# Routed tiles of two 64-slot parts, with the second part's expert weights copied one tile ahead by ScalarE

## The diff under test

A tile of 128 slots now consists of two parts of 64, and each part has an expert of its own. So 4096 / 64 + 15 = 79 parts in 40 tiles hold any routing. PE runs both layers with two matmuls in place of one: the first part's 64 stationary columns at column 0 of the array with weights addressed by the register, the second part's at column 64 with weights read from fixed buffers (`w13_second`, `w2_second`). ACT fills these two buffers of each kind, the first layer's for tile t+1 and the second layer's for tile t in step t, from the expert's weights at an address in a register. `w13_second` lies in the first 512 columns of `xnT`, and `hidT_parts` moves there too. The ring of gathered tiles has three places, not four. The routing arithmetic ranks slots by parts.

```diff
-NT = B * P * TOPK // P + E - 1
+PARTS = 2
+PW = P // PARTS
+NT = -(-(B * P * TOPK // PW + E - 1) // PARTS)
...
-RING = 4
+RING = 3
+FLOOR_PART = 0.5 - 0.5 / PW
...
-        tile_expert = sb("tile_expert", [P, NT], I32)
+        part_expert = sb("part_expert", [P, NT * PARTS], I32)
+        w2_second = sb("w2_second", [P, 2, D])
...
-        hidT_parts = nc.alloc_sbuf_tensor_at("hidT_parts", [P, 2, 2, MACRO], F32R, offset=gathered_at)
+        xnT_later = nc.alloc_sbuf_tensor_at("xnT_later", [P, DC, B * P], F32R, offset=xnT_at)
+        hidT_parts = xnT_later[:, :, 0:MACRO].rearrange("p (i w) n -> p i w n", i=2)
+
+        w13_second = [xnT[:, :, u * 2 * I:(u + 1) * 2 * I] for u in range(2)]
...
+                    need(pe, second_w13, t)
                     for c in range(DC):
-                        mm = pe.matmul(bank[4 + v][:, 0:2 * I], xgT[:, v, c * P:(c + 1) * P],
-                                       w13[:, bass.ds(expert[t - 1] * DC + c, 1), :], start=(c == 0), stop=(c == DC - 1))
+                        at = c * P + PW
+                        pe.matmul(bank[4 + v][0:PW, 0:2 * I], xgT[:, v, c * P:at],
+                                  w13[:, bass.ds(expert[t - 1] * DC + c, 1), :], start=(c == 0), stop=(c == DC - 1),
+                                  tile_position=(0, 0))
+                        mm = pe.matmul(bank[4 + v][PW:P, 0:2 * I], xgT[:, v, at:(c + 1) * P], w13_second[v][:, c, :],
+                                       start=(c == 0), stop=(c == DC - 1), tile_position=(0, PW))
                     mm.then_inc(up_done, 1)
...
-                    expert[t] = pe.value_load(tile_expert[0:1, t:t + 1], min_val=0, max_val=E - 1)
+                    expert[t] = pe.value_load(part_expert[0:1, t * PARTS:t * PARTS + 1], min_val=0, max_val=E - 1)
...
-                    pe.matmul(bank[2 + u][:, :], hidT[:, u, :], w2[:, bass.ds(expert[t - 2], 1), :],
-                              start=True, stop=True).then_inc(y_done, 1)
+                    need(pe, second_w2, t - 1)
+                    pe.matmul(bank[2 + u][0:PW, :], hidT[:, u, 0:PW], w2[:, bass.ds(expert[t - 2], 1), :],
+                              start=True, stop=True, tile_position=(0, 0))
+                    pe.matmul(bank[2 + u][PW:P, :], hidT[:, u, PW:P], w2_second[:, u, :],
+                              start=True, stop=True, tile_position=(0, PW)).then_inc(y_done, 1)
...
+            act.wait_ge(experts_done, 1)
+            act.wait_ge(w13_loaded, 16)
+            act.wait_ge(w2_loaded, 16)
+            act.wait_ge(su_done, IC)
+            w13_of = w13.rearrange("p (e c) n -> p e c n", e=E)
+            second = {}
+
+            def copy_w13(t):
+                second[t] = act.value_load(part_expert[0:1, t * PARTS + 1:t * PARTS + 2], min_val=0, max_val=E - 1)
+                need(act, up_done, t - 1)
+                nc.scalar.activation(w13_second[t % 2], w13_of[:, bass.ds(second[t], 1), :, :].rearrange(
+                    "p a c n -> p (a c) n"), ACT.Copy).then_inc(second_w13, 1)
+
+            def copy_w2(t):
+                need(act, y_done, t - 1)
+                nc.scalar.activation(w2_second[:, t % 2, :], w2[:, bass.ds(second[t], 1), :].rearrange("p a n -> p (a n)"),
+                                     ACT.Copy).then_inc(second_w2, 1)
+
+            copy_w13(0)
+
             def tile_step(t):
...
                     nc.scalar.activation(xgT[:, u, :], bank[u][:, :], ACT.Copy).then_inc(xgT_saved, 1)
+                if tile_has(t, -1):
+                    copy_w13(t + 1)
+                if tile_has(t, 0):
+                    copy_w2(t)
```

More of the change, by code:

```diff
@@ L65, in flamingo_block @@
         xs = sb("xs", [P, B, D])
+        xnT_at = nc.sbuf_base
         xnT = sb("xnT", [P, DC, B * P])
@@ L75, in flamingo_block @@
         shared = sb("shared", [P, 4 * D])
-        gathered_at = nc.sbuf_base
         gathered = sb("gathered", [P, RING, D])
@@ L139, in flamingo_block @@
         place = own(B * E)
-        place_k = own(TOPK * B * E).rearrange("p (k n) -> p k n", k=TOPK)
         slot_f = own(TOPK * B).rearrange("p (k b) -> p k b", k=TOPK)
@@ L147, in flamingo_block @@
         slot_hot = logitsT.bitcast(BF16).rearrange("p (n s) -> p n s", n=TOPK * B)
-        tile_hot_f32 = own(3 * D)
+        tile_hot_f32 = own(max(2 * D, TOPK * B * NT))
         tile_hot = tile_hot_f32[:, 0:TOPK * B * NT].bitcast(BF16).rearrange("p (n w t) -> p n w t", n=TOPK * B, w=2)
@@ L151, in flamingo_block @@
         token_f = own(NT)
-        passed = own(NT * E)
-        expert_f = own(NT)
+        iota_s = own(NT * PARTS)
+        passed = own(NT * PARTS * E)
+        place_k = passed[:, 0:TOPK * B * E].rearrange("p (k n) -> p k n", k=TOPK)
+        expert_f = own(NT * PARTS)
         gap = own(2 * B)
@@ L216, in flamingo_block @@
             sem(n) for n in ("xgT_done", "xgT_saved", "up_done", "silu_done", "hid_done"))
+        second_w13, second_w2 = sem("second_w13"), sem("second_w2")
         hidT_done, hidT_saved, y_done, y_saved = (sem(n) for n in ("hidT_done", "hidT_saved", "y_done", "y_saved"))
@@ L348, in _ @@
                     pool.iota(iota_p, [[1, P]], base=0, channel_multiplier=0, allow_small_or_imprecise_dtypes=True).then_inc(consts_p, 1)
+                    pool.iota(iota_s, [[1, NT * PARTS]], base=0, channel_multiplier=0, allow_small_or_imprecise_dtypes=True).then_inc(consts_p, 1)
                     pool.iota(own_p, [[0, 1]], base=0, channel_multiplier=1, allow_small_or_imprecise_dtypes=True).then_inc(consts_p, 1)
@@ L915, in _ @@
             dve.wait_ge(logits_turned, 1)
-            dve.wait_ge(consts_p, 7)
+            dve.wait_ge(consts_p, 8)
             then(nc.vector.tensor_copy(logits, bank[2][:, :].rearrange("p (b e) -> p b e", b=B)[:, :, 0:E + 1]))
@@ L948, in _ @@
             then(nc.vector.tensor_reduce(count_e, bank[4][:, 0:B * E].rearrange("p (b e) -> p e b", b=B), AX.X, ALU.add))
-            then(nc.vector.tensor_scalar(tiles_e, count_e, 1.0 / P, (P - 1.0) / P - FLOOR, ALU.mult, ALU.add))
+            then(nc.vector.tensor_scalar(tiles_e, count_e, 1.0 / PW, (PW - 1.0) / PW - FLOOR_PART, ALU.mult, ALU.add))
             then(nc.vector.tensor_copy(tiles_int, tiles_e))
@@ L955, in _ @@
             then(nc.vector.tensor_tensor(end_e, start_e, tiles_e, ALU.add))
-            then(nc.vector.tensor_scalar(place, bank[3][:, 0:B * E], 1.0 / P, -FLOOR, ALU.mult, ALU.add))
-            then(nc.vector.tensor_copy(full_int, place))
+            then(nc.vector.scalar_tensor_tensor(place.rearrange("p (b e) -> p b e", b=B),
+                                                start_e.unsqueeze(1).to_broadcast([P, B, E]), float(PW),
+                                                bank[3][:, 0:B * E].rearrange("p (b e) -> p b e", b=B), ALU.mult, ALU.add))
+            then(nc.vector.tensor_scalar(full_tiles, place, 1.0 / P, -FLOOR, ALU.mult, ALU.add))
+            then(nc.vector.tensor_copy(full_int, full_tiles))
             then(nc.vector.tensor_copy(full_tiles, full_int))
-            then(nc.vector.scalar_tensor_tensor(place, full_tiles, -1.0 * P, bank[3][:, 0:B * E], ALU.mult, ALU.add))
-            then(nc.vector.tensor_tensor(full_tiles.rearrange("p (b e) -> p b e", b=B), full_tiles.rearrange("p (b e) -> p b e", b=B),
-                                         start_e.unsqueeze(1).to_broadcast([P, B, E]), ALU.add))
+            then(nc.vector.scalar_tensor_tensor(place, full_tiles, -1.0 * P, place, ALU.mult, ALU.add))
             for table, result in ((place, slot_f), (full_tiles, tile_f)):
@@ L982, in _ @@
             then(nc.vector.tensor_tensor(passed.rearrange("p (t e) -> p t e", e=E),
-                                         end_e.unsqueeze(1).to_broadcast([P, NT, E]),
-                                         iota_t.unsqueeze(2).to_broadcast([P, NT, E]), ALU.is_le))
+                                         end_e.unsqueeze(1).to_broadcast([P, NT * PARTS, E]),
+                                         iota_s.unsqueeze(2).to_broadcast([P, NT * PARTS, E]), ALU.is_le))
             then(nc.vector.tensor_reduce(expert_f, passed.rearrange("p (t e) -> p t e", e=E), AX.X, ALU.add))
             then(nc.vector.tensor_scalar(expert_f, expert_f, E - 1.0, None, ALU.min))
-            nc.vector.tensor_copy(tile_expert[:, :], expert_f)
+            nc.vector.tensor_copy(part_expert[:, :], expert_f)
             dve.wait_ge(slots_done, 1)
```

## What the kernel has to compute

```python
x = x + jnp.tanh(g_xattn[0]) * xattn(_layernorm(x), ctx_512, ctx_512, Wc, bc)     # x: [16, 128, 512]
x = x + jnp.tanh(g_ffn[0]) * ffn(_layernorm(x), ...)

# ffn: H = 512, E = 16 experts, I = 128, IS = 512, TOP_K = 2, T = 2048 tokens
routing = jax.nn.softmax(x @ gate_w.T, axis=-1)
topw, sel = jax.lax.top_k(routing, TOP_K)
topw = topw / jnp.sum(topw, axis=-1, keepdims=True)
combine = jnp.zeros((T, E)).at[jnp.arange(T)[:, None], sel].set(topw)
hmid = jax.nn.silu(jnp.einsum('th,eih->tei', x, w1)) * jnp.einsum('th,eih->tei', x, w3)
moe_out = jnp.einsum('tei,ehi->th', hmid * combine[:, :, None], w2)
shared = jax.nn.silu(x @ ws_gate.T) * (x @ ws_up.T) @ ws_down.T
out = moe_out + jax.nn.sigmoid(x @ shared_gate_w.T) * shared
```

## Where the time went without the edit

| what | value |
|---|---|
| median of 3 runs | 483.08 us (482.89 to 484.2) |
| the profiled execution's own time | 483.82 us |
| its span | 482.3 us |
| PE, DVE, ACT, POOL busy | 439.9, 286.0, 209.9, 182.0 us |
| PE busy in 234 to 300 us (routed stage) | 66.00 of 66 us |
| ACT busy in 234 to 300 us | 17.60 of 66 us |
| DVE busy in 234 to 300 us | 24.48 of 66 us |
| share of DMA engines in 234 to 300 us | 0.51 |
| granted TensorE clock, mean | 0.993 of full speed |

### One profiled run, no edit

One profiled execution on the slowest core, in us unless ns is written; L12 is line 12 of the kernel. 1 busy time (PEld: TensorE's weight loads), 2 busy tenths in 40 slices (PEclk: granted clock), 3 DMA queues, 4 the chain that ended last, 5 costly groups with the idle time before them and its releaser, 6 DMA issues.

```text
span 482.3 us, 8503 instructions
## 1 busy us (share of the span) xinstructions
PE 439.9 (91%) x2622; PEld 314.5 (65%) x2622; DVE 286.0 (59%) x659; ACT 209.9 (44%) x745; POOL 182.0 (38%) x206
## 2 busy tenths in 40 slices
PE   2758998999899897988999999999999999999997
PEld 2445566666666654344777777777777588888885
DVE  4549989998998737962233333333333677856513
ACT  2758998898899704000222222222222532212111
POOL 3545677577666600030322332233220077740000
PEclk9979999999999999999999999999999999999999
DMA  6806442332221008837455455555553268850202
GB/s 182 234 2 231 123 151 71 92 104 68 83 73 43 24 34 332 376 133 305 129 164 157 162 173 174 155 159 170 166 162 111 87 180 258 255 180 1 87 0 87
DMA packets 27529, 68.46 MB, mean 142 GB/s; under 512 B 5280, under 2 KB 5280, under 8 KB 27232
## 3 DMA queue, kind: packets, MB, share of 16 engines
q1 hardware_dynamic: 21168, 47.23, 27.2%
q0 software_dynamic: 6320, 20.71, 15.2%
HBM read 47.22 MB, written 20.71 MB: 141 GB/s over the span
## 4 chain that ended last, share of the span: by engine, by line
PE 74%; DVE 12%; ACT 9%; issue 4%; DMA 1%; POOL 0%; DVEq 0%; ACTq 0%
PE bank L608 19%; PE bank L579 18%; PE bank L384 9%; PE bank L595 8%; ACT experts L667 7%; PE bank L425 5%; PE bank L442 3%; PE bank L493 3%; PE bank L430 2%; PE bank L477 2%; PE bank L484 1%; DVE experts L803 1%; DVE experts L816 1%; PE bank L572 1%; DVE oT_parts L821 1%
## 5 line engine op out<-in xcount | busy, mean ns | idle before, releaser
L363 POOL DMA_INDIRECT gathered<-xn_dram,slot_token x47 | 44.7, 950 | 139.3 <-PE bank L384 106.3
L579 PE MATMUL bank<-experts,shared 128*128 x376 | 92.4, 389 | 1.0 <-ACT shared L729 1.0
L667 ACT ACTIVATE experts<-bank,experts 128x128 f32<-128x128 f32 x256 | 91.9, 418 | 2.2 <-DVE experts L803 2.2
L579 PEld LDWEIGHTS bank<-experts,shared 128*128 128x128 f32 x376 | 67.6, 189 | 25.1 <-issue 17.8
L327 POOL TENSOR_TENSOR experts<-experts 128x512 f32<-128x512 f32 x64 | 66.1, 1042 | 45.2 <-DVE experts L810 45.2
L384 PE MATMUL bank<-ident,experts 128*128 128x128 f32 x384 | 60.6, 290 | 18.8 <-DVE experts L798 9.9
L384 PEld LDWEIGHTS bank<-ident,experts 128*128 128x128 f32 x384 | 45.3, 146 | 40.2 <-DVE experts L798 13.3
L667 ACT ACTIVATION_READ_ACCUMULATOR experts<-bank,experts 128x1 f32 x256 | 66.3, 259 | 0.0
L608 PE MATMUL bank<-x_parts,ws_parts 128*128 128x512 f32 x264 | 61.7, 391 | 0.0
L725 ACT ACTIVATE silu_c<-bank 128x128 f32<-128x128 f32 x47 | 13.0, 278 | 102.2 <-PE bank L579 102.2
L608 PEld LDWEIGHTS bank<-x_parts,ws_parts 128*128 128x128 f32 x264 | 49.6, 188 | 10.7 <-issue 0.5
(11 more groups left out here) (131 smaller groups left out, 607.9 us busy)
## 6 DMA issues: line engine op xcount, KB each, us to landing
y_dram<-shared SPq DMA_DIRECT2D x47, 256.0 KB, 2.9
xs<-x SPq DMA_DIRECT2D x16, 256.0 KB, 3.1
experts<-keys_t SPq DMA_DIRECT2D x64, 64.0 KB, 1.9
xn_dram<-experts SPq DMA_DIRECT2D x16, 256.0 KB, 3.2
experts<-w_t SPq DMA_DIRECT2D x1, 4096.0 KB, 14.2
out<-xs SPq DMA_DIRECT2D x16, 256.0 KB, 2.9
ws_down<-wc_t SPq DMA_DIRECT2D x1, 1024.0 KB, 7.9
ws_gate<-wsg_t SPq DMA_DIRECT2D x1, 1024.0 KB, 7.5
```

The lines of the kernel that those rows point to most:

```text
L363: pool.indirect_dma_start(gathered[:, t % RING, :], None, xn_dram, bass.IndirectOffsetOnAxis(ap=slot_token[:, t:t + 1].bitcast(U32), axis= ...
L579: mm = pe.matmul(bank[4 + v][:, 0:2 * I], xgT[:, v, c * P:(c + 1) * P], w13[:, bass.ds(expert[t - 1] * DC + c, 1), :], start=(c == 0), sto ...
L667: last = nc.scalar.activation(probs[:, h * P:(h + 1) * P], bank[j][:, g * P:(g + 1) * P], ACT.Exp, bias=neg_max[:, h:h + 1], accum_out=row ...
```

## Timing with the edit

The kernel needs nearly the same time, 0.38% more.

| | kernel before | changed kernel |
|---|---|---|
| median of 20 runs | 483.38 us (482.63 to 484.91) | 485.22 us (482.69 to 487.0) |
| ratio to before | | 1.0038, 95% interval 1.0026 to 1.005 |
| the profiled execution's own time, span | 483.82, 482.3 us | 486.9, 485.0 us |
| PE, DVE, ACT busy | 439.9, 286.0, 209.9 us | 443.0, 278.3, 266.7 us |
| granted TensorE clock, mean | 0.993 | 0.978 |

What follows compares the result with a forecast made beforehand. The prediction took TensorE to bound the routed stage and summed 483.08 - 22.5 (seven steps) + 2 (doubled issues) + 1 (ScalarE's copies) + 1 (first copy) = 464.6 us, range 459 to 474.

Steps and rivals of the forecast that it cites:

- one term, for TensorE's halves: Routed step on TensorE: issuing twice as many matmuls of half the columns adds 0.05 us per step, 2 us in all.
- Seven steps of 3.21 us fall away: Routed stage: the change removes seven of 47 TensorE-bound steps, 7 x 3.21 = 22.5 us less.
- the three terms added there for the halves and the copies: Routed stage: 2 us for doubled issues, about 1 us for ScalarE's copies per step, 1 us once for the first copy.
- The halves run side by side: Both routed layers: two half-width matmuls overlap, as four narrow attention matmuls do, 1.06 us against 1.02 for one full matmul.
- the feared 580 us: Routed layers: halves don't overlap, steps cost 1.97 + 1.02 us more, about 580 us; any slower result had chance 0.09.
- 0.05 us per step, 2 us in all, for the doubled issues: Routed step on TensorE: allowance for issuing twice as many matmuls, each with half the stationary columns.
- ScalarE has room for the two copies: Routed step on ScalarE: work with both copies is 2.57 us, leaving 0.64 us for register loads, addresses and waits.
- The 0.03 us per step added for it: Routed step: allowance for a full ScalarE delaying TensorE, about 1 us in all.
- The ring of three gathers costs nothing: Routed stage: three places for gathered tiles were priced at nothing.
- The first copy delays the stage's start by 1 us: Start of routed stage: ScalarE's first copy stands ahead of the first save after the loads, 1 us once.

## Review

### Why the prediction was wrong

The forecast was 464.6 us, range 459 to 474, faster with a chance of 0.87. The time was 485.22 us, 0.4% slower than before. Most of the mechanism was right; one term, for TensorE's halves, was sized at a tenth of what it is.

**Main cause.** Each change of TensorE between full-width (128 stationary columns) and half-width (64) matmuls cost about 0.13 us on average, and the routed step has four of them: the transposes are full-width, both layers half-width. Four changes made the step 3.73 us instead of 3.21, over 40 steps 20.8 us, which is nearly all of the 7 x 3.21 = 22.5 us that the seven removed tiles gave. Splitting the matmuls in the kernel before, with no copies and 47 tiles, gave the same 3.73 us step and 507.49 us. Full-width matmuls with 40 tiles and all copies (the second part's slots get the first part's weights) gave 3.20 us and 464.53 us. Only reordering TensorE's work so that two changes remain gave 3.43 us and 473.41 us. At a change the weights of the next matmul are no longer loaded ahead of it: for the transpose of `hid` the load of 0.14 us started 0.43 us before the matmul in the kernel before, and together with it in the changed one. The Trainium skill, "TensorEngine Tiling (Array Packing)", section "Key Properties", says that a change of tiling mode, unlike a change of tile, drains the engine. These traces agree: 0.08 to 0.15 us more where the width changes, and no extra time between the two half-width layers.

Point by point:

- *Seven steps of 3.21 us fall away.* Right. The kernel with full-width matmuls and 40 tiles started its routed stage 1.28 us later and the next stage 21.16 us earlier, 22.44 us in all; its median gained 484.12 - 464.53 = 19.6 us. That its 464.53 us meet the forecast's 464.6 us is chance: of the three terms added there for the halves and the copies it has only the late start.
- *The halves run side by side.* Right: pairs of 256 streamed elements follow every 0.215 us, and full-width matmuls of that length every 0.216 us. Two halves one after another, the feared 580 us, did not happen.
- *0.05 us per step, 2 us in all, for the doubled issues.* This is the step that failed. The term was 0.52 us per step, 20.8 us in all, and its cause was another: not the number of matmuls, which cost nothing inside a run of half-width work, but the changes of width at the ends of each run.
- *ScalarE has room for the two copies.* Right: 2.55 us of work in a step, idle 0.94 us before silu. The 0.03 us per step added for it was not needed.
- *The ring of three gathers costs nothing.* Right: with it and full-width matmuls the step was 3.20 us.
- *The first copy delays the stage's start by 1 us.* Right in its own size, 228.78 against 227.84 us, but short of its effect. In the changed kernel's profile the clock was 1.2 GHz for about 10 us at the start of the stage, and the first two steps took 11.02 us where the kernel with the first copy moved ahead took 7.06. That is 4.0 us in a profile that has the fall, and the forecast had no term for it; the medians differ by 2.5 us for both parts together. What brings the clock down is open: with the copy as late, the full-width kernel kept 2.4 GHz in its profile, and the reordered one lost it for about 3.4 us.
  Not every run has the loss: two of the changed kernel's 20 have a mean clock above 0.99, and they took 482.87 and 482.69 us, near the 483.38 - 22.5 + 20.8 + 0.9 = 482.6 us that come out with no loss by the clock.

The sum with the measured terms, at the end of the routed stage: -22.5 (seven steps) + 20.8 (changes of width) + 0.9 (later start) + 4.0 (clock) = +3.2 us, where the two profiles show 380.83 - 378.27 = +2.6 us at the start of the next stage. Most of the rest is one step's change: between the first layers of 40 tiles lie 39 steps, 0.5 us less.

**The price stood in the trace of the kernel before, and was read past.** The forecast compared 1.06 us busy for four narrow matmuls in the attention with 1.02 us for one full-width matmul. Busy time ends with the last record and does not say when the next work may start. The timeline of PE in the kernel before, in two attention stretches:

```profile
104.25 1.07 PE L456 MATMUL bank<-experts 128*32 128x512 f32 x8
105.25 0.66 PE L384 MATMUL bank<-ident,experts 128*128 128x128 f32 x4
```
```profile
122.83 1.06 PE L456 MATMUL bank<-experts 128*32 128x512 f32 x8
123.69 1.08 PE L468 MATMUL bank<-xnT,gates 128*32 128x128 f32 x32
```

Before narrow work of the same width the next start came 0.86 us later, the same as from a full-width second layer to the full-width transpose. Before full-width work it came 1.00 us later. The trace has eleven stretches of the second kind, all at 1.00 us, and three of the first, all at 0.86. The difference, 0.14 us, times 4 changes and 40 steps is 22.4 us, and the forecast with it 464.6 + 22.4 - 2 = 485.0 us. That this is so near 485.22 is partly luck: it has 1.6 us too much for the changes and nothing for the clock.

Could the transposes be half-width too, and the step have no change at all? The same page of the Trainium skill, section "Gotcha 2: Feature Incompatibilities", excludes float32 transposes from column tiling; it was not tried here.

### What to carry to other kernels

When a matmul is split over column groups, count how often TensorE changes width in a step and price each change by start-to-start times, not by busy time; here about 0.13 to 0.15 us each. Put work of one width together: the same instructions in another order took the 3.73 us step to 3.43 us. Work that is harmless in a running pipeline, as ScalarE's copies, can still cost time where the pipeline starts: the first of them held the first layer back by about 1 us.

### What the runs showed of the hardware

- A change of width cost 0.14 to 0.15 us from full to half and 0.08 to 0.15 us from half to full, in float32, at 2.4 GHz. At the change the weight load started with its matmul; between matmuls of one width it started 0.11 to 0.43 us ahead.
- Half-width weight loads were hidden behind running half-width matmuls: loads of 0.14 us for each half, and a new pair each 0.215 us, with no gap.
- A copy from SBUF to SBUF by ScalarE at a register address took 1058 ns for 1024 elements and 613 ns for 512, against 618 ns for 512 at a fixed address.
- The granted clock at the start of the routed stage, by TensorE's idle time before and after the first 0.63 us of transposes: with 1.43 and 1.98 us it fell to 0.50 for about 10 us; with 1.42, 0.25 (before a second set of transposes) and 1.07 us it fell for about 3.4 us; with 1.18 and 0.85 us, and with 1.87 us behind transposes that followed matmuls at once, it stayed at 1.00. One profile of each.
